# Local attention with its masks in array quadrants, row sums from ScalarE and output copies on VectorE

## The chip, the cores and the metric

The kernel runs on one core of a Trainium2 chip. TensorE (PE in the profile) multiplies matrices into PSUM, which has 8 banks of 128 partitions x 512 f32. VectorE (DVE), ScalarE (ACT) and GpSimd (POOL) work on SBUF; the first two can read PSUM too. SyncE (SP) issues the DMAs. Each engine runs its own list of instructions in order, and semaphores order them between engines. The metric is the device time of the whole program in microseconds, the median of several runs.

## The reference

Eight blocks in a row work on x (4 sequences of 512 tokens, width 256): four cross attentions and four feed-forward blocks. The change touches the third feed-forward block, which is a small transformer of its own: 6 layers, 16 heads of 64, attention within windows of 64 tokens and the window before. Cut to what matters:

```python
def local_attention(q, k, v):            # q, k, v: [b, 16, 512, 64]
    # window i of 64 queries sees the keys of windows i-1 and i
    mask = (it < jb) | (it > jb + 64) | (jb == -1)
    sim = jnp.einsum('bhwie,bhwje->bhwij', bq, bk2) * QK_SCALE
    sim = jnp.where(mask, -jnp.finfo(sim.dtype).max, sim)
    attn = jax.nn.softmax(sim, -1)
    return jnp.einsum('bhwij,bhwje->bhwie', attn, bv2)

for i in range(6):
    x = attn_layer(shift_tokens(x), Wqkv[i], q_scale[i], k_scale[i], Wo[i]) + x   # rotary tables on q and k
    x = ffn_layer(shift_tokens(x), ln_g[i], ln_b[i], W1[i], b1[i], W2[i], b2[i]) + x
```

## The kernel before

`local_transformer` does this block in 24 passes (6 layers x 4 sequences, `PASSES`). Each engine has its own function bodies, written out by hand; their order is fixed by the code. A pass has two parts.

`attention(it)` does scores to output projection of sequence `it`. `rest(it, nxt)` does the feed-forward part of `it` and, between its steps (the list of `steps`), the q, k, v projections, rotation and transposes of the next pass `nxt`; it ends with the scores, maxima and exponentials of pair 0 of `nxt`.

The attention goes by pairs of heads, p = 0 to 7, with 128 queries x 128 keys tiles, four (`NT`) to a head. On TensorE, iteration i does `scores(i + 1)`, `turn_prob(i - 1)` (eight transposes of the probabilities), `values(i - 2)` (16 products) and `project_out(i - 3, 0)`; the second half of the output projection comes at the end. `scores` first writes the mask into the PSUM bank by a matmul with the identity (L1537), and the scores (L1544) are added to it: 16 matmuls of 64 rows x 64 columns, which lie in four quadrants of the array (the row half is the head of the pair, `a2`, the column half is the window's parity). It waits for `p_ready` of the pair two before, whose banks it takes over, and in pair 0 and 4 for the last transposed keys (`turn_taken`).

For each head h VectorE does `normalise(h)`: the sum of the exponentials (L1742), its reciprocal (L1744) and the product (L1747), and then `maximum(h + 2)` (L1736). After head 2 it also splits the next pass's input into a high and a low part (`stage`, L1687 and L1707). In the last pass of a layer it multiplies the rotary tables of the next layer by the head scales after head 5 (`scale_tables`, L1683).

ScalarE does, for pair i, the 8 exponentials (L1934, each of one 128x128 tile with the negative maximum as bias), the copy of the turned probabilities out of PSUM (`take_turned`, L1944) and the copy of the output of pair i - 2 (`take_out`, L1949), for which `project_out` and the next `values` wait (`o_taken`; there is one output bank).

GpSimd splits newly loaded weights (`split_block`, L1872 and L1874): those of the feed-forward part during the attention of the first pass of a layer, the next layer's Wqkv during that of the fourth. SyncE loads them as soon as VectorE raises `tok_free` at the start of these attentions.

## Time and profile before

| | |
|---|---|
| median of 3 runs | 4636.47 us (4625.86 to 4638.9) |
| profiled execution | 4629.92 us, span 4628.1 us |
| TensorE busy | 4093.5 us, 88% of the span, 26874 matmuls |
| VectorE busy | 2817.4 us, 61% |
| ScalarE busy | 2058.3 us, 44% |
| GpSimd busy | 1222.5 us, 26% |
| mean granted TensorE clock | 0.938 of full speed |

The costliest groups of the page that the change touches are L1934 on ScalarE (434.9 us busy) and L1747, L1736 and L1742 on VectorE (309.5, 259.5 and 259.1 us). Of TensorE's idle time, 130.9 us stand ahead of L1559, the transposes of the probabilities, and were ended by L1747.

How to read it: busy time of an engine says little by itself, since all of them run at once. What an instruction group costs is read from the place where another engine waits for it, in a timeline; TensorE's ends in the profile are modelled, so steps between the starts of its groups are more exact than the groups' own lengths. A line number is that of the kernel before; in the changed kernel the same code stands some lines later.

### The profile page before, as it was taken

What the parts mean: (1) busy time and instruction counts of PE and PEld (TensorE: products, weight loads), DVE (VectorE), ACT (ScalarE), POOL (GpSimd) and SP (SyncE); (2) the same over time, 40 slices, a digit from 0 to 9 for tenths busy, and PEclk for the clock granted to TensorE, in tenths of its full rate; (3) what the DMA queues carried; (4) which work ended last, traced back from release to release, by engine and by line L of the source; (5) the groups of instructions that cost most, each with busy time, mean ns of one, the idle gap of its engine ahead of it and who ended that gap; (6) DMA issues with size and microseconds to landing.
All of it is one profiled execution on the core that took longest, in us unless ns stands there. A gap on an engine that the chain in (4) does not pass through costs nothing. (4 is left out here: it accounts for less than half of the span.)

```text
span 4628.1 us, 67765 instructions
## 1 busy us (share of the span) xinstructions
PE 4093.5 (88%) x26874; PEld 2157.1 (47%) x26874; DVE 2817.4 (61%) x4707; ACT 2058.3 (44%) x4045; POOL 1222.5 (26%) x1020
## 2 busy tenths in 40 slices
PE   7989878885899899989999889999899899997988
PEld 2544334342455555444555445444455455443543
DVE  2321347425777777777777777767777777764432
ACT  1221222122555555555555555555555556552232
POOL 0000000002422453344422453344422443330000
PEclk8999989897999999999999999999999999998899
DMA  1000000002100110011100110011100110000000
GB/s 56 1 21 0 12 19 1 19 19 58 33 13 17 49 35 17 17 38 37 33 13 17 49 35 17 17 38 38 33 13 17 49 35 17 17 17 30 0 22 19
DMA packets 70813, 114.12 MB, mean 25 GB/s; under 512 B 21676, under 2 KB 41321, under 8 KB 70249
## 3 DMA queue, kind: packets, MB, share of 16 engines
q1 hardware_dynamic: 70504, 109.85, 8.7%
q8 instruction: 214, 3.51, 0.3%
q14 instruction: 95, 0.77, 0.1%
HBM read 61.59 MB, written 4.19 MB: 14 GB/s over the span
## 5 line engine op out<-in xcount | busy, mean ns | idle before, releaser
L1856 POOL TENSOR_TENSOR l2f_by_token<-l2f_by_token,l2f_sin_part 128x512 f32<-128x512 f32 x384 | 509.0, 1329 | 1973.7 <-DVE l2f_sin_part L1728 1973.7
L41 PE MATMUL l2f_ps<-l2f_wqkv,l2f_xs 128*128 128x512 f32 x1152 | 678.3, 589 | 63.6 <-DVE l2f_sin_part L1728 36.2
L1934 ACT ACTIVATE l2f_by_token<-l2f_ps,l2f_neg_max 128x128 f32<-128x128 f32 x1536 | 434.9, 377 | 297.9 <-DVE l2f_neg_max L1736 295.5
L1862 POOL TENSOR_TENSOR l2f_by_token<-l2f_by_token,l2f_rnorm 128x512 f32<-128x512 f32 x384 | 410.4, 1100 | 209.8 <-ACT l2f_rnorm L1912 209.8
L42 PE MATMUL l2f_ps<-l2f_wqkv_low,l2f_xs 128*128 128x512 bf16 x1152 | 451.1, 392 | 0.0
L43 PE MATMUL l2f_ps<-l2f_wqkv,l2f_xs_low 128*128 128x512 bf16 x1152 | 448.7, 390 | 0.0
L1724 DVE TENSOR_TENSOR l2f_by_token<-l2f_ps,l2f_rotary 128x512 f32<-128x512 f32 x384 | 262.7, 684 | 200.1 <-ACT l2f_qk_squares L1901 196.0
L1583 PE MATMUL l2f_ps<-l2f_qT,l2f_wo 128*128 128x512 f32 x768 | 380.5, 618 | 0.0
L1559 PE MATMUL l2f_ps<-ident,l2f_by_token 128*128 128x128 f32 x1536 | 238.9, 293 | 130.9 <-DVE l2f_by_token L1747 130.4
L42 PE MATMUL l2f_ps<-l2f_lows,l2f_w 128*128 128x512 bf16 (+2 forms) x864 | 349.5, 405 | 0.0
L41 PE MATMUL l2f_ps<-l2f_xn_high,l2f_w 128*128 128x512 f32 (+1 forms) x576 | 334.9, 581 | 8.8 <-DVE l2f_lows L1803 6.1
L1901 ACT ACTIVATE l2f_qk_squares<-l2f_ps 128x512 f32<-128x512 f32 x384 | 222.4, 592 | 238.0 <-PE l2f_ps L43 237.9
L1747 DVE TENSOR_TENSOR l2f_by_token<-l2f_by_token,l2f_denominators 128x512 f32<-128x512 f32 x384 | 309.5, 806 | 13.3
L41 PEld LDWEIGHTS l2f_ps<-l2f_wqkv,l2f_xs 128*128 128x128 f32 x1152 | 219.6, 191 | 202.3 <-DVE l2f_sin_part L1728 54.4
L1736 DVE TENSOR_REDUCE l2f_neg_max<-l2f_ps 128x4 f32<-128x512 f32 x384 | 259.5, 681 | 48.1 <-PE l2f_ps L1544 48.1
L1522 PE MATMUL l2f_ps<-ident,l2f_by_token 128*128 128x128 f32 x1536 | 225.6, 274 | 60.1 <-ACT l2f_qT L1924 55.7
L1559 PEld LDWEIGHTS l2f_ps<-ident,l2f_by_token 128*128 128x128 f32 x1536 | 176.8, 147 | 203.3 <-DVE l2f_by_token L1747 133.6
L1742 DVE TENSOR_REDUCE l2f_denominators<-l2f_by_token 128x4 f32<-128x512 f32 x384 | 259.1, 675 | 5.9 <-ACT l2f_by_token L1934 5.8
L1728 DVE TENSOR_TENSOR l2f_sin_part<-l2f_ps,l2f_rotary 128x512 f32<-128x512 f32 x384 | 260.5, 678 | 0.0
L1729 DVE TENSOR_REDUCE l2f_sumsq<-l2f_qk_squares 128x8 f32<-128x512 f32 x384 | 258.7, 674 | 0.0
L1812 DVE SCALAR_TENSOR_TENSOR l2f_rstd<-l2f_ps,l2f_b,l2f_rstd 128x512 f32<-128x512 f32 x144 | 107.9, 749 | 240.4 <-ACT l2f_rstd L1986 240.4
L42 PEld LDWEIGHTS l2f_ps<-l2f_wqkv_low,l2f_xs 128*128 128x128 bf16 x1152 | 111.9, 97 | 302.3 <-issue 289.1
(425 smaller groups left out, 7428.0 us busy)
## 6 DMA issues: line engine op xcount, KB each, us to landing
l2f_v_by_window<-l2f_v_by_window SPq DMA_DIRECT2D x168, 256.0 KB, 3.1
l2f_by_token<-in_L_ffn_Wqkv SPq DMA_DIRECT2D x72, 256.0 KB, 2.7
l2f_by_token<-in_L_ffn_W SPq DMA_DIRECT2D x36, 256.0 KB, 2.7
l2f_wo<-in_L_ffn_Wo SPq DMA_DIRECT2D x6, 1024.0 KB, 5.5
l2f_rotary<-in_rotary SPq DMA_DIRECT2D x6, 512.0 KB, 3.5
x<-in_xT SPq DMA_DIRECT2D x2, 1024.0 KB, 6.5
l0f_w<-in_L_ffn_W SPq DMA_DIRECT2D x2, 1024.0 KB
l1f_weights<-in_L_ffn_w SPq DMA_DIRECT2D x2, 1024.0 KB, 6.3
```

Of the source, the lines that this page charges most:

```text
L41: pe.matmul(out, weights[0].bitcast(F32R), moving[0].bitcast(F32R), start=start, stop=False)
L42: pe.matmul(out, upper(weights[0]), moving[1], start=False, stop=False)
L43: return pe.matmul(out, weights[1], upper(moving[0]), start=False, stop=stop)
L1559: ins = pe.transpose(ps[:, 4 + a2, t * P:(t + 1) * P], prob[:, p % 2, n * P:(n + 1) * P], K.ident[:, :])
L1583: return pe.matmul(ps[:, Y_BANK[m], :], wo[:, p, m * P:(m + 1) * P], qT[:, p, :], start=p == 0, stop=p == NP - 1)
L1724: dve.tensor_tensor(to, part, cos, ALU.mult)
L1728: dve.tensor_tensor(sn, swapped, sin, ALU.mult).then_inc(qk_taken.sem, 1)
L1736: dve.tensor_reduce(negmax[:, h % 4, :], tiles, AX.X, ALU.max, negate=True).then_inc(s_max.sem, 1)
L1747: dve.tensor_tensor(tiles, tiles, r, ALU.mult).then_inc(p_norm.sem, 1)
L1856: pool.tensor_tensor(part, part, tsn[:, n % 2, :], ALU.add).then_inc(rope_ready.sem, 1)
L1862: pool.tensor_tensor(view, view, r, ALU.mult).then_inc(tok_ready.sem, 1)
L1934: ins = act.activation(prob[:, p % 2, (a2 * NT + t) * P:(a2 * NT + t + 1) * P], ps[:, h % 4, t * P:(t + 1) * P], ACT.Exp, bias=negmax[:, h ...
```

## The change

Four things change in `local_transformer`, and the constant `masks` with them.

- `scores`: each mask matmul over the full array becomes two over a quarter of it, with 64 rows of the identity and of the mask. The mask constant is laid out as the two halves side by side, repeated in both halves of the partitions, so it is twice as large.
- The exponentials write their sum over the row to `den` by the instruction's accumulator output (`accum_out`); VectorE's sum goes.
- The copy of the output of a pair moves from ScalarE to VectorE.
- `stage` moves from after head 2 to behind all heads, before the last two output copies; `scale_tables` moves behind those copies.

```diff
                 for a2 in range(2):
                     if p == 0 and a2 == 1:
                         pe.wait_ge(turn_taken.sem, turn_taken.at(it, 14))
-                    pe.matmul(ps[:, 2 * (p % 2) + a2, :], identb[:, :], masks[:, :], start=True, stop=False)
+                    rows = slice(a2 * hd, (a2 + 1) * hd)
+                    for half in range(2):
+                        pe.matmul(ps[half * W:(half + 1) * W, 2 * (p % 2) + a2, :], identb[rows, rows], masks[rows, half, :],
+                                  start=True, stop=False)
...
-                dve.tensor_reduce(den[:, h % 4, :], tiles, AX.X, ALU.add).then_inc(sum_done.sem, 1)
-                dve.wait_ge(sum_done.sem, sum_done.at(it, h + 1))
                 dve.reciprocal(den[:, h % 4, :], den[:, h % 4, :]).then_inc(rec_ready.sem, 1)
...
+            def take_out(it, p):
+
+                dve.wait_ge(o_ready.sem, o_ready.at(it, p + 1))
+                dve.tensor_copy(qT[:, p, :], ps[:, 6, :]).then_inc(o_taken.sem, 1)
...
                 for h in range(H):
-                    if h == 6 and qkv_of is not None:
-                        scale_tables(qkv_of)
                     normalise(it, h)
                     if h + 2 < H:
                         maximum(it, h + 2)
-                    if h == 2 and nxt is not None:
-
-                        dve.wait_ge(x_done.sem, x_done.at(it))
-                        stage(nxt)
+                    if h % 2 and h >= 5:
+                        take_out(it, h // 2 - 2)
+                if nxt is not None:
+
+                    dve.wait_ge(x_done.sem, x_done.at(it))
+                    stage(nxt)
+                take_out(it, NP - 2)
+                take_out(it, NP - 1)
+                if qkv_of is not None:
+                    scale_tables(qkv_of)
...
                         ins = act.activation(prob[:, p % 2, (a2 * NT + t) * P:(a2 * NT + t + 1) * P],
-                                             ps[:, h % 4, t * P:(t + 1) * P], ACT.Exp, bias=negmax[:, h % 4, t:t + 1])
+                                             ps[:, h % 4, t * P:(t + 1) * P], ACT.Exp, bias=negmax[:, h % 4, t:t + 1],
+                                             accum_out=den[:, h % 4, t:t + 1])
...
-                def take_out(p):
-
-                    act.wait_ge(o_ready.sem, o_ready.at(it, p + 1))
-                    act.activation(qT[:, p, :], ps[:, 6, :], ACT.Copy).then_inc(o_taken.sem, 1)
-
-                for i in range(1, NP + 2):
+                for i in range(1, NP + 1):
                     if i < NP:
                         exponentials(it, i)
-                    if i <= NP:
-                        take_turned(i - 1)
-                    if i >= 2:
-                        take_out(i - 2)
+                    take_turned(i - 1)
```

On TensorE, one pair in the middle of an attention, from the transposes of the probabilities (L1559) over the value products (L1574) and the output projection (L1583) to the masks and scores of the next pair. Before:

```order
L1559 MATMUL l2f_ps<-ident,l2f_by_token 128x128 x8
L1574 MATMUL l2f_ps<-l2f_sin_part,l2f_v_by_window 64x64 x16
L1583 MATMUL l2f_ps<-l2f_qT,l2f_wo 128x512
L1537 MATMUL l2f_ps<-masks,ident_bf 128x512 x2
L1544 MATMUL l2f_ps<-l2f_kT,l2f_qT 64x128 x16
```

After:

```order
L1562 MATMUL l2f_ps<-ident,l2f_by_token 128x128 x8
L1577 MATMUL l2f_ps<-l2f_sin_part,l2f_v_by_window 64x64 x16
L1586 MATMUL l2f_ps<-l2f_qT,l2f_wo 128x512
L1539 MATMUL l2f_ps<-masks,ident_bf 64x512 x4
L1547 MATMUL l2f_ps<-l2f_kT,l2f_qT 64x128 x16
```

The order stays; two masks of 128 rows have become four of 64, in the same place.

On VectorE, in a plain pass. Before, around heads 2 and 3: `by_token` holds the probabilities, `xs` the next input.

```order
L1742 TENSOR_REDUCE l2f_denominators<-l2f_by_token 128x4
L1744 RECIPROCAL l2f_denominators<-l2f_denominators 128x4
L1747 TENSOR_TENSOR l2f_by_token<-l2f_by_token,l2f_denominators 128x512
L1736 TENSOR_REDUCE l2f_neg_max<-l2f_ps 128x4
L1687 TENSOR_SCALAR l2f_xs<-x 128x512 x2
L1707 TENSOR_TENSOR l2f_xs_low<-x,l2f_xs 128x512 x2
L1742 TENSOR_REDUCE l2f_denominators<-l2f_by_token 128x4
L1744 RECIPROCAL l2f_denominators<-l2f_denominators 128x4
L1747 TENSOR_TENSOR l2f_by_token<-l2f_by_token,l2f_denominators 128x512
```

After, the end of the attention, from the last maximum (of head 15) to the sum into x (L1776):

```order
L1739 TENSOR_REDUCE l2f_neg_max<-l2f_ps 128x4
L1753 COPY l2f_qT<-l2f_ps 128x512
L1745 RECIPROCAL l2f_denominators<-l2f_denominators 128x4
L1748 TENSOR_TENSOR l2f_by_token<-l2f_by_token,l2f_denominators 128x512
L1745 RECIPROCAL l2f_denominators<-l2f_denominators 128x4
L1748 TENSOR_TENSOR l2f_by_token<-l2f_by_token,l2f_denominators 128x512
L1753 COPY l2f_qT<-l2f_ps 128x512
L1690 TENSOR_SCALAR l2f_xs<-x 128x512 x2
L1710 TENSOR_TENSOR l2f_xs_low<-x,l2f_xs 128x512 x2
L1753 COPY l2f_qT<-l2f_ps 128x512 x2
L1776 TENSOR_TENSOR x<-l2f_ps,x 128x512 x2
```

The split now stands behind the last head, with three output copies around it, and a head is a reciprocal and a product.

## Rows read from the trace of the kernel before

**Rows 1.** Table by stretch: attention of a plain, first, fourth, last pass.

```profile
core 0: us, PE busy (x) PEld busy (x) DVE busy (x) ACT busy (x) POOL busy (x), PEclk, DMA share, GB/s
1295.70:1344.10 48.40, 44.50 (x593) 28.82 (x591) 34.62 (x68) 29.22 (x77) 0.00 (x0) 0.96 0.01 2
1685.50:1739.00 53.50, 47.05 (x593) 30.58 (x591) 40.30 (x67) 29.18 (x77) 22.78 (x20) 0.90 0.15 41
2066.90:2128.10 61.20, 49.23 (x593) 32.08 (x590) 48.03 (x73) 28.93 (x76) 32.05 (x24) 0.86 0.18 53
4149.20:4194.80 45.60, 43.36 (x592) 27.51 (x589) 32.40 (x64) 28.72 (x77) 0.00 (x0) 1.00 0.01 2
```

**Rows 2.** Groups by line: line engine op tiles xcount | busy us, mean ns | idle before.

```profile
L1934 ACT ACTIVATE l2f_by_token<-l2f_ps,l2f_neg_max 128x128 f32<-128x128 f32 x1536 | 434.9, 377 | 297.9 <-DVE l2f_neg_max L1736 295.5
...
L1747 DVE TENSOR_TENSOR l2f_by_token<-l2f_by_token,l2f_denominators 128x512 f32<-128x512 f32 x384 | 309.5, 806 | 13.3
...
L1544 PEld LDWEIGHTS l2f_ps<-l2f_kT,l2f_qT 64*64 64x64 f32 x6144 | 177.8, 140 | 83.3 <-issue 83.3
...
L1949 ACT ACTIVATE l2f_qT<-l2f_ps 128x512 f32<-128x512 f32 x192 | 116.7, 608 | 92.1 <-PE l2f_ps L1574 88.3
```

**Rows 3.** TensorE's timeline, a plain pass: start, us, instruction [idle before <-releaser].

```profile
1301.83 0.60 PE L1537 MATMUL l2f_ps<-masks,ident_bf 128*128 128x512 bf16 x2 [1.12 <-ACT l2f_by_token L1934]
...
1306.31 1.08 PE L1559 MATMUL l2f_ps<-ident,l2f_by_token 128*128 128x128 f32 x4 [2.26 <-DVE l2f_by_token L1747]
...
1314.13 0.59 PE L1537 MATMUL l2f_ps<-masks,ident_bf 128*128 128x512 bf16 x2
1314.66 1.10 PE L1544 MATMUL l2f_ps<-l2f_kT,l2f_qT 64*64 64x128 f32 x32
1315.69 1.09 PE L1559 MATMUL l2f_ps<-ident,l2f_by_token 128*128 128x128 f32 x8
...
1318.76 0.59 PE L1537 MATMUL l2f_ps<-masks,ident_bf 128*128 128x512 bf16 x2
...
1340.36 3.70 PE L1583 MATMUL l2f_ps<-l2f_qT,l2f_wo 128*128 128x512 f32 x8
```

**Rows 4.** VectorE's timeline, the same pass.

```profile
1302.64 0.75 DVE L1687 TENSOR_SCALAR l2f_xs<-x 128x512 fp32r<-128x512 f32 x2
1303.43 1.29 DVE L1707 TENSOR_TENSOR l2f_xs_low<-x,l2f_xs 128x512 bf16<-128x512 f32 x2
...
1317.43 0.67 DVE L1742 TENSOR_REDUCE l2f_denominators<-l2f_by_token 128x4 f32<-128x512 f32 x1
1318.14 0.18 DVE L1744 RECIPROCAL l2f_denominators<-l2f_denominators 128x4 f32<-128x4 f32 x1
1318.35 0.69 DVE L1747 TENSOR_TENSOR l2f_by_token<-l2f_by_token,l2f_denominators 128x512 f32<-128x512 f32 x1
1318.96 0.68 DVE L1736 TENSOR_REDUCE l2f_neg_max<-l2f_ps 128x4 f32<-128x512 f32 x1
...
1344.10 1.29 DVE L1766 TENSOR_TENSOR x<-l2f_ps,x 128x512 f32<-128x512 f32 x2 [12.11 <-PE l2f_ps L1583]
```

**Rows 5.** ScalarE's timeline, the same pass.

```profile
1294.10 2.18 ACT L1934 ACTIVATE l2f_by_token<-l2f_ps,l2f_neg_max 128x128 f32<-128x128 f32 x8 [0.97 <-DVE l2f_neg_max L1736]
...
1321.45 1.02 ACT L1944 ACTIVATE l2f_qk_squares<-l2f_ps 128x1024 f32<-128x1024 f32 x1 [0.63 <-PE l2f_ps L1559]
...
1323.03 2.17 ACT L1934 ACTIVATE l2f_by_token<-l2f_ps,l2f_neg_max 128x128 f32<-128x128 f32 x8
```

**Rows 6.** Timelines: VectorE in a fourth pass and its tables alone; GpSimd's last split.

```profile
2086.22 1.35 DVE L1747 TENSOR_TENSOR l2f_by_token<-l2f_by_token,l2f_denominators 128x512 f32<-128x512 f32 x1
...
2088.10 5.65 DVE L1683 TENSOR_TENSOR l2f_rotary<-l2f_rotary,l2f_qk_scales 128x256 f32<-128x256 f32 x6
...
1095.05 1.57 DVE L1683 TENSOR_TENSOR l2f_rotary<-l2f_rotary,l2f_qk_scales 128x256 f32<-128x256 f32 x6 [3.79 <-DMA l2f_qk_scales<-in_L_ffn_k_scale]
...
2102.05 1.27 POOL L1874 TENSOR_TENSOR l2f_wqkv_low<-l2f_by_token,l2f_wqkv 128x512 bf16<-128x512 f32 x1
```

More of the change, by code:

```diff
@@ L2313, in load_constants @@
         loaded = s.sig("constants_loaded").sem
-        mask = s.sb("masks_f32", [P, T])
+        mask = s.sb("masks_f32", [P, 2, T])
         block = s.block()
@@ L2338, in _ @@
             dve.tensor_scalar(K.negident[:, :], K.ident[0:16, 0:16], -1.0, None, ALU.mult)
-            dve.tensor_copy(K.masks[:, :], mask[:, :])
+            dve.tensor_copy(K.masks[:, :, :], mask[:, :, :])
 def store_x(nc, K, out):
```

9 lines of the change are left out of this document (5 added, 4 removed).

## The prediction

> **What bounds the kernel now.** I read the stretches first [rows 1]. The changed code runs in the attention of 24 passes (the copies of L1949 are 192, eight to a pass [rows 2]). There are three sorts. A plain pass takes 48.4 us, of which TensorE is busy 44.5; there are twelve. The first pass of a layer, in which GpSimd splits the feed-forward weights, takes 53.5 (six of them); the fourth, in which it splits the next Wqkv and VectorE also scales the rotary tables, 61.2 (five; the sixth layer's is the last pass). The last pass has nothing to stage and takes 45.6 at full clock. So the same TensorE work, 43.4 us in the last pass, takes 45.6 to 61.2 depending on what VectorE has to do. The attention has the masks of pairs 1 to 7 (pair 0's lie in the rest before it); I call the start of pair k's masks mask k.
>
> Next, TensorE's timeline in a plain pass [rows 3]. From mask 5 on, 18.4 us into the pass, it is gapless: 4.63 us to mask 6 (1314.13 to 1318.76). There TensorE is the bound. Before that it waits: 1.12 for the exponentials ahead of mask 3, then 2.26 for VectorE's normalised probabilities. The whole pass has 3.9 us without TensorE work.
>
> Then VectorE's timeline [rows 4]. A head costs it sum 0.71, reciprocal 0.21, product 0.61, maximum 0.6, start to start: 2.13, 4.27 a pair against TensorE's 4.63. The split of the next input (0.75 and 1.29, 2.0 together) stands between heads, and that is the 2.26 us gap. With GpSimd running it is worse: the product has a mean of 0.806 over all 384 [rows 2], a clean one being 0.69; in the middle of a fourth pass it takes 1.35, and the six table products take 5.65 where they took 1.57 alone [rows 6].
>
> **The change, part by part.**
> 1. The sum goes: 384 reduces, 0.71 a head. The maximum and product stay. VectorE then has 0.21 + 0.61 + 0.6 = 1.42 a head, 2.85 a pair.
> 2. The output copy comes to VectorE. Its duration there is not in the trace; the maximum reads the same 128x512 from PSUM in 0.68, start to start 0.6. Bounds 0.4 and 0.7; I take 0.6. VectorE: 3.45 a pair, 0.8 below before. Beside GpSimd the product costs 0.66 more in a fourth pass. The mean says less for the others: 0.116 x 384 is 45 us, of which the fourth passes with some ten such heads hold 33, and 12 are left for the first passes, 0.2 to 0.4 a head. So VectorE needs 4.8 a pair in a fourth pass, above TensorE's pace, and about 4.1 in a first one, below it.
>  The copy adds a wait. It stands after the second maximum of a pair, about 3.5 us into the pair, and the value products end 3.4 us into it (1.04 for the scores [rows 3], the rest of a pair's 4.36 in order). Behind it is queued the next head's normalising, wanted by transposes over 2 us later. It costs nothing while VectorE has its 0.9 us of slack in a pair; in the fourth passes it is inside the 4.8.
>  In the tail, the last copy: the 3.70 us of L1583 from 1340.36 are four matmuls, and the first two of them are of pair 6, so pair 7's output is wanted only 1.85 us after its products end. A copy of 0.7 hides under that, and the one before it likewise.
> 3. ScalarE loses the 0.6 copy and gets an accumulator output on each of 1,536 exponentials. Now eight follow each other in 2.17 us of 0.37 each, so 0.257 start to start, and a pair costs 8 x 0.257 + 0.95 for the turned probabilities + 0.5 = 3.5 [rows 5]. No row shows an accumulator output. Lower bound 0. Upper bound a further exponential without overlap, 0.377 [rows 2]. The nearest thing is an instruction without elements: the 1024-element copy takes 1.02 to 1.04 and the 512 one 0.6 [rows 2, 5], so 128 elements are 0.11 and an overlapped instruction without them is 0.15. I take 0.10, between free and that: 0.36 an exponential, 2.9 + 0.95 = 3.85 a pair. Both ends are kept below.
> 4. The masks. Two full-array matmuls take 0.53 to the first score (1314.13 to 1314.66), the sixteen 64x64 scores behind them 1.03 for 128 columns each. An f32 matmul of 512 columns over the full array takes 0.92 (3.70 for four), so 0.23 for 128; a score takes 0.064, so 3.6 run at a time. Four masks of 64 rows and columns in the same four quadrants, each 0.22 alone, should take about 0.27: 0.26 less a pair. If each ran alone they would take 0.88, 0.35 more than now; these are the ends (+0.35, -0.3).
>  A word against this: the Trainium skill, TensorEngine Tiling (Array Packing), Restrictions, says that column tiling turns fast weight load off, so four loads of 64 columns would replace two fast ones. The trace has the quadrant loads of the scores at 0.140 us each [rows 2], and they pass beside the matmuls. By the rule, with the loads bare, four times 0.14 are 0.56 and the masks gain nothing: 45 us less gain than my sum. The trace speaks for the first reading.
> 5. Input split and tables go behind the heads. In the tail VectorE waits 12.1 us before L1766 [rows 4]. The split fits between two copies, also at double length beside GpSimd. The tables then start when GpSimd's last split has ended (2102.05 + 1.27 is 37 us into that pass [rows 6]), so they cost 1.57, done before the attention ends.
> 6. The mask constant is twice as long (256 KB more at the start, where nothing runs beside the load): between 0 and 3 us, I take 1.5.
>
> The second rule that speaks against is in VectorE: DVE Perf Modes, the section on the TRN2 errata: from PSUM to SBUF VectorE takes (120 + 512)/0.96 = 658 ns and ScalarE (172 + 512)/1.2 = 570. The trace agrees on ScalarE, 0.608. By it the copy costs 0.09 more on VectorE; off the path it changes the sum by nothing.
>
> **The sum for a plain pass**, from its start. The first eight exponentials start 1.6 before it (1294.10) and now take 2.9: to 1.4. Two copies like L1949's, 0.5 each start to start, follow: 2.4. Head 2: to 4.0; head 3: 5.5. Mask 3 at 5.5, where it was 6.1 (1301.83). Turned copy 0.95, heads 4 and 5, 2.9: mask 4 at 9.45. From here ScalarE's 3.85 and VectorE's 3.45 are below TensorE's 4.63 - 0.27 = 4.36: mask 5 at 13.8 against 18.4. Masks 5, 6 and 7 save 0.27 each. Gain 4.6 + 0.8 = 5.4, of which I count 5.2, for a pass of 43.2.
>  First pass: the heads ahead of mask 5 come later beside GpSimd, 1.1 us over plain: 44.3, gain 9.2. Fourth pass: 4.8 from about head 2 to the last, seven pairs of 0.44 over TensorE's pace and 1.3 at their start, 4.4 over plain, and 1 for an interval at half clock: 48.6, gain 12.6. Last pass: the same 43.2, gain 2.4.
>  12 x 5.2 + 6 x 9.2 + 5 x 12.6 + 2.4 = 183. Masks of pair 0, which lie in the rest: 24 x 0.15 = 4. Start: -1.5. Total 185. The profiled execution took 4629.9, span 4628.1; minus 185 is 4445. The median of the runs, 4636.5, lies 6.5 above: **4451**.
>
> **The rivals.**
> - Clock. The granted clock was 0.96 in the plain pass, with its gap of 2.26, 0.86 in the fourth, and 1.00 in the last, which has no split in it [rows 1, 3]. 0.04 x 48.4 is 1.9 us of TensorE's work at its lower level, 1.2 instead of 2.4 GHz. After the change mask 3 has a gap near 1.7 us ahead. If that lowers the clock once a pass as the longer one did, 1.9 us each come back: 46, so 4497.
> - ScalarE becomes the bound. At 0.25 more an exponential (0.51), a pair is 5.0: mask 5 at 17.7, mask 7 at 27.7, plain passes gain nothing; first ones 5, fourth ones 12.5: 92 gained, 4545.
> - **Slower**: the accumulator at the upper end, 0.377 more. Mask 7 waits for the 48 exponentials of heads 0 to 11, so 0.12 on top of the last case is 5.8 a pass, 139 in all: 4684. It decides from 0.33 more (0.08 x 48 x 24 = 92). [...] Against: nothing else in the trace of this kernel is that slow per issue.
> - Masks one at a time: 0.35 more instead of 0.26 less, 8 x 24 x 0.61 = 117: 4568.
>
> **How the numbers follow.** Main case 0.60, own range 4422 to 4478 (the accumulator between 0 and 0.15 moves mask 4, which 24 exponentials stand ahead of, by 2.4 us down and 1.2 up a pass, of which the gaps hold about half). Clock 0.13. ScalarE the bound 0.13, masks 0.04, slower 0.07, and 0.03 for an accumulator so near 0.33 that the two cancel. Below 0.3%, 14 us, a measurement of this kernel can't be told from no change. Faster 0.60 + 0.13 + 0.13 + 0.04 = 0.90, same 0.03, slower 0.07. The range goes from 4420 to 4545: main, clock, and the ScalarE case, 0.17 left out.
>
> **What would show it.** No L1742 group; eight exponentials in about 2.9 instead of 2.17 us; VectorE's copy at about 0.68; the step from mask to first score about 0.27 instead of 0.53, and mask to mask 4.36; no gap above 2 us in a plain pass, PEclk 1.00 there; attention stretches of about 43, 44 and 49 us; L1766 idle ahead still several us, the tables in 1.6. I am wrong if ScalarE is busy without a break in the attention and TensorE waits for it at the masks, if the masks take 0.5 or more, or if the clock stays at 0.96 or lower.

## The result, and the profile after

The changed kernel took 4403.87 us (median of 4 runs, 4395.61 to 4406.95) against 4635.0 us before (4 runs, 4625.86 to 4638.9). The ratio is 0.9501, interval 0.9482 to 0.952. It is faster, as forecast, but by 231 us where 184 were forecast, and 16 us below the lower end of the range. The profiled execution took 4395.61 us, span 4393.8, at a mean granted clock of 0.956.

The table by stretch shows the attention of a plain, a first, a fourth and the last pass, as [rows 1] did. Its columns: length, then busy time and number of instructions of each engine, the granted clock, the DMA share.

```profile
core 0: us, PE busy (x) PEld busy (x) DVE busy (x) ACT busy (x) POOL busy (x), PEclk, DMA share, GB/s
1282.50:1324.70 42.20, 40.40 (x606) 27.49 (x605) 29.27 (x59) 29.41 (x130) 0.00 (x0) 1.00 0.01 2
1644.50:1687.30 42.80, 40.54 (x606) 27.51 (x605) 32.56 (x59) 29.59 (x130) 24.99 (x20) 1.00 0.19 51
2003.30:2047.40 44.10, 40.87 (x606) 27.49 (x605) 38.88 (x65) 30.06 (x130) 33.33 (x24) 1.00 0.25 73
3918.80:3961.00 42.20, 40.40 (x605) 27.30 (x604) 27.30 (x55) 29.39 (x130) 0.00 (x0) 1.00 0.01 2
```

The four lengths, 48.4, 53.5, 61.2 and 45.6 before, now lie within 2 us of each other, the clock is full in all of them, and TensorE is busy 93 to 96% of each. I forecast 43.2, 44.3, 48.6 and 43.2. The attention of all 24 passes together went from 1252.5 to 1028.3 us. That sum (24 stretches like these, each from the masks of pair 1 to the last output product) is used below beside the times: 224 of the 234 us by which the span fell are in it. Not all of a plain pass's gain need be the waits that the change removed: before, nine of the twelve took 48.3 us at clock 0.96 and one 48.20 at 0.93, but one took 47.57 at 1.00 and one 47.55 at 0.96; their mean is 48.2.

The groups that answer to [rows 2]; the last column is the idle time ahead.

```profile
L1944 ACT ACTIVATE l2f_by_token<-l2f_ps,l2f_neg_max 128x128 f32<-128x128 f32 x1536 | 547.3, 415 | 33.5 <-DVE l2f_neg_max L1739 33.5
L1944 ACT ACTIVATION_READ_ACCUMULATOR l2f_by_token<-l2f_ps,l2f_neg_max 128x1 f32 x1536 | 379.0, 255 | 0.0
L1748 DVE TENSOR_TENSOR l2f_by_token<-l2f_by_token,l2f_denominators 128x512 f32<-128x512 f32 x384 | 317.6, 827 | 13.2
L1753 DVE COPY l2f_qT<-l2f_ps 128x512 f32<-128x512 f32 x192 | 130.9, 682 | 130.6 <-PE l2f_ps L1577 130.6
L1539 PEld LDWEIGHTS l2f_ps<-masks,ident_bf 64*64 64x64 bf16 x768 | 24.1, 103 | 137.7 <-ACT l2f_by_token L1944 67.9 <-issue 53.0 <-ACT l2f_kT L1934 16.8
```

The accumulator is an instruction of its own, 255 ns by the group, one behind each exponential. VectorE's copy has a mean of 0.682 us. The sum's group is gone.

TensorE's timeline of the plain pass (start, us, instruction, idle before):

```profile
1282.52 0.41 PE L1539 MATMUL l2f_ps<-masks,ident_bf 64*64 64x512 bf16 x4
1282.76 1.04 PE L1547 MATMUL l2f_ps<-l2f_kT,l2f_qT 64*64 64x128 f32 x32
...
1287.58 0.41 PE L1539 MATMUL l2f_ps<-masks,ident_bf 64*64 64x512 bf16 x4 [1.48 <-ACT l2f_by_token L1944]
...
1291.28 0.41 PE L1539 MATMUL l2f_ps<-masks,ident_bf 64*64 64x512 bf16 x4 [0.32 <-ACT l2f_by_token L1944]
...
1295.66 0.41 PE L1539 MATMUL l2f_ps<-masks,ident_bf 64*64 64x512 bf16 x4
...
1300.04 0.41 PE L1539 MATMUL l2f_ps<-masks,ident_bf 64*64 64x512 bf16 x4
```

The 2.26 us gap of [rows 3] is gone. Two waits are left, both for exponentials: mask 3 is 5.06 us into the pass, mask 4 is 8.76, mask 5 is 13.14, and mask to mask is then 4.38. From mask to first score it is 0.24.

ScalarE in the same pass, around the turned copy ahead of mask 4:

```profile
1286.72 0.36 ACT L1944 ACTIVATE l2f_by_token<-l2f_ps,l2f_neg_max 128x128 f32<-128x128 f32 x1
1286.97 0.21 ACT L1944 ACTIVATION_READ_ACCUMULATOR l2f_by_token<-l2f_ps,l2f_neg_max 128x1 f32 x1
1287.06 0.37 ACT L1944 ACTIVATE l2f_by_token<-l2f_ps,l2f_neg_max 128x128 f32<-128x128 f32 x1
...
1287.40 1.03 ACT L1955 ACTIVATE l2f_qk_squares<-l2f_ps 128x1024 f32<-128x1024 f32 x1
1288.31 0.39 ACT L1944 ACTIVATE l2f_by_token<-l2f_ps,l2f_neg_max 128x128 f32<-128x128 f32 x1
```

An exponential starts 0.34 us after the one before (1286.72 to 1287.06) where it was 0.257: the accumulator costs 0.09 of the path, not its 0.255. A pair costs 8 x 0.345 + 0.91 = 3.7.

VectorE in the fourth pass, one pair and then the end of the attention:

```profile
2018.51 0.67 DVE L1753 COPY l2f_qT<-l2f_ps 128x512 f32<-128x512 f32 x1
2019.11 0.16 DVE L1745 RECIPROCAL l2f_denominators<-l2f_denominators 128x4 f32<-128x4 f32 x1
2019.31 1.37 DVE L1748 TENSOR_TENSOR l2f_by_token<-l2f_by_token,l2f_denominators 128x512 f32<-128x512 f32 x1
2020.60 0.68 DVE L1739 TENSOR_REDUCE l2f_neg_max<-l2f_ps 128x4 f32<-128x512 f32 x1
2021.20 0.16 DVE L1745 RECIPROCAL l2f_denominators<-l2f_denominators 128x4 f32<-128x4 f32 x1
2021.39 0.96 DVE L1748 TENSOR_TENSOR l2f_by_token<-l2f_by_token,l2f_denominators 128x512 f32<-128x512 f32 x1
2022.27 0.68 DVE L1739 TENSOR_REDUCE l2f_neg_max<-l2f_ps 128x4 f32<-128x512 f32 x1
2022.87 0.67 DVE L1753 COPY l2f_qT<-l2f_ps 128x512 f32<-128x512 f32 x1
...
2031.49 0.67 DVE L1753 COPY l2f_qT<-l2f_ps 128x512 f32<-128x512 f32 x1
...
2035.73 2.07 DVE L1690 TENSOR_SCALAR l2f_xs<-x 128x512 fp32r<-128x512 f32 x2
2037.83 3.10 DVE L1710 TENSOR_TENSOR l2f_xs_low<-x,l2f_xs 128x512 bf16<-128x512 f32 x2
...
2044.41 1.56 DVE L1686 TENSOR_TENSOR l2f_rotary<-l2f_rotary,l2f_qk_scales 128x256 f32<-128x256 f32 x6
```

VectorE works without a break, and from copy to copy it needs (2031.49 - 2018.51) / 3 = 4.33 us a pair, just below TensorE's 4.38. I had forecast 4.8. The split of the input still takes 5.2 us beside GpSimd instead of 2.0, but nobody waits for it there, and the tables take 1.56 where they took 5.65 [rows 6].

This pass is 1.8 us longer than the plain one. TensorE's timeline shows the waits that the plain pass does not have:

```profile
2015.09 1.15 PE L1577 MATMUL l2f_ps<-l2f_sin_part,l2f_v_by_window 128*64 128x64 f32 x32 [0.63 <-DVE l2f_qT L1753]
...
2031.02 0.66 PE L1562 MATMUL l2f_ps<-ident,l2f_by_token 128*128 128x128 f32 x4 [0.16 <-DVE l2f_by_token L1748]
2032.31 1.15 PE L1577 MATMUL l2f_ps<-l2f_sin_part,l2f_v_by_window 128*64 128x64 f32 x32 [0.63 <-DVE l2f_qT L1753]
```

The value products wait twice for VectorE's output copy: for the first copy, which is queued behind the long products of heads 4 and 5 (mask 5 comes at 13.9 and not 13.1), and in the last round. That round has no masks and scores, so TensorE needs 3.1 us for it in the plain pass (1305.62 to 1308.69, from transposes to transposes), and VectorE is late for it though it keeps up with 4.38.

### The profile page after: what moved, and what is told of

The parts are those of the page before. It is cut to its first block and busy times, and to the rows that moved or that the text cites. A ratio compares the mean times of both kernels' runs of the same rounds, so it can differ in the third digit from the quotient of the medians.

```text
span 4393.8 us, 69685 instructions
## 1 busy us (share of the span) xinstructions
PE 3966.3 (90%) x27258; PEld 2110.3 (48%) x27258; DVE 2659.9 (61%) x4515; ACT 2073.1 (47%) x5389; POOL 1238.0 (28%) x1020
## 5 line engine op out<-in xcount | busy, mean ns | idle before, releaser
L1944 ACT ACTIVATE l2f_by_token<-l2f_ps,l2f_neg_max 128x128 f32<-128x128 f32 x1536 | 547.3, 415 | 33.5 <-DVE l2f_neg_max L1739 33.5
L1944 ACT ACTIVATION_READ_ACCUMULATOR l2f_by_token<-l2f_ps,l2f_neg_max 128x1 f32 x1536 | 379.0, 255 | 0.0
L1522 PE MATMUL l2f_ps<-ident,l2f_by_token 128*128 128x128 f32 x1536 | 228.6, 277 | 60.0 <-ACT l2f_qT L1934 55.6
L1522 PEld LDWEIGHTS l2f_ps<-ident,l2f_by_token 128*128 128x128 f32 x1536 | 186.8, 142 | 141.3 <-issue 76.7
L43 PE MATMUL l2f_ps<-l2f_xn_high,l2f_w_low 128*128 128x512 bf16 (+1 forms) x576 | 229.4, 398 | 0.0
```

What stands on the lines that cost most here:

```text
L43: return pe.matmul(out, weights[1], upper(moving[0]), start=False, stop=stop)
L1522: ins = pe.transpose(ps[:, bank, c * P:(c + 1) * P], qk_tok[:, t % 2, u * BANK + c * P:u * BANK + (c + 1) * P], K.ident[:, :])
L1944: ins = act.activation(prob[:, p % 2, (a2 * NT + t) * P:(a2 * NT + t + 1) * P], ps[:, h % 4, t * P:(t + 1) * P], ACT.Exp, bias=negmax[:, h ...
```

## The experiments

In all of them the time is compared with the kernel before on the same chip. "Against the changed kernel" means the difference of the two ratios times 4630; the two were not timed side by side, and their intervals together leave 11 to 13 us of it uncertain. The sum over the 24 attentions comes from the profiled execution and is steadier: within an execution the plain passes repeat to 0.03 us, except in the kernel before, with and without GpSimd thinned (47.6 to 48.4), and in moves alone (45.6 to 46.0).

| kernel | ratio, interval | against before, us | attention sum | plain, mean | first, mean | fourth, mean |
|---|---|---|---|---|---|---|
| before | 1 | 0 | 1252.5 | 48.2 | 53.8 | 61.2 |
| masks alone | 0.9971, 0.9956 to 0.9987 | -13 | 1242.1 | 47.5 | 54.0 | 60.6 |
| sums alone | 0.9785, 0.9758 to 0.9813 | -100 | 1143.2 | 45.0 | 49.4 | 52.5 |
| moves alone | 0.979, 0.976 to 0.9819 | -97 | 1150.4 | 45.6 | 49.3 | 52.2 |
| copy alone | 1.0114, 1.0078 to 1.0149 | +53 | 1315.9 | 50.7 | 57.2 | 63.2 |
| sums and moves | 0.9532, 0.9511 to 0.9553 | -217 | 1049.6 | 43.7 | 43.9 | 43.7 |
| changed | 0.9501, 0.9482 to 0.952 | -231 | 1028.3 | 42.2 | 43.1 | 44.2 |
| changed, full masks | 0.9551, 0.9538 to 0.9564 | -208 | 1055.6 | 43.7 | 44.3 | 44.5 |
| changed, VectorE sums | 0.993, 0.9915 to 0.9945 | -32 | 1216.0 | 48.6 | 52.4 | 54.0 |
| changed, split after head 2 | 0.9648, 0.9628 to 0.9668 | -163 | 1102.6 | 43.6 | 48.0 | 49.8 |
| changed, tables ahead of head 6 | 0.9574, 0.9556 to 0.9592 | -197 | 1059.5 | 42.2 | 42.8 | 50.7 |
| changed, copies on ScalarE | 0.9491, 0.9477 to 0.9504 | -236 | 1024.6 | 42.5 | 42.9 | 42.9 |
| changed, first six copies on ScalarE | 0.9481, 0.9467 to 0.9496 | -240 | 1025.8 | 42.6 | 43.0 | 42.8 |
| changed, copies by sort of pass | 0.9479, 0.9463 to 0.9496 | -241 | 1022.0 | 42.2 | 43.1 | 42.9 |
| before, GpSimd thinned | 0.9874, 0.9852 to 0.9897 | -58 | 1191.6 | 48.2 | 53.8 | 49.1 |
| changed, GpSimd thinned | 0.9506, 0.9491 to 0.9521 | -229 | 1018.4 | 42.2 | 43.1 | 42.2 |

**Theory.** The time is TensorE's path; a part of the change is worth what it takes off the waits on that path, so its worth depends on the others. The rival: each part has its own price, as my sum had it, with 4.8 us a pair for VectorE beside GpSimd. First each part alone.

**Masks alone.** The edit, in the kernel before (the constant is laid out to match):

```diff
-                    pe.matmul(ps[:, 2 * (p % 2) + a2, :], identb[:, :], masks[:, :], start=True, stop=False)
+                    rows = slice(a2 * hd, (a2 + 1) * hd)
+                    for half in range(2):
+                        pe.matmul(ps[half * W:(half + 1) * W, 2 * (p % 2) + a2, :], identb[rows, rows], masks[rows, half, :],
+                                  start=True, stop=False)
```

> The kernel before with the masks in quadrants, nothing else. Theory A (a part saves only where TensorE is not already waiting for another engine): before mask 5 of a pass TensorE waits for VectorE anyway, so only masks 5 to 7, part of mask 4, and those of pair 0 in the rest save their 0.29 us (0.53 to 0.24, as in the changed kernel): about 1.2 us a pass, 29 in all, so about 4606 against 4635; still less in the fourth passes. Theory B (each saving counts): 8 masks x 24 passes x 0.29 = 55, so 4580.

Measured: 4615.14 us, 13 less by the ratio, and 10 less in the attention sum; below even the 29 of theory A, and far from 55. The plain pass gained 0.7 us on average (48.2 to 47.5), where I had 1.2. The six first passes gained nothing and the fourth ones 0.6: there TensorE waits for VectorE nearly all the time. Theory A holds in kind, not in size: its gain for the plain pass was too large, and I had counted it for all passes.

**Sums alone.** In the kernel before:

```diff
-                dve.tensor_reduce(den[:, h % 4, :], tiles, AX.X, ALU.add).then_inc(sum_done.sem, 1)
-                dve.wait_ge(sum_done.sem, sum_done.at(it, h + 1))
...
-                                             ps[:, h % 4, t * P:(t + 1) * P], ACT.Exp, bias=negmax[:, h % 4, t:t + 1])
+                                             ps[:, h % 4, t * P:(t + 1) * P], ACT.Exp, bias=negmax[:, h % 4, t:t + 1],
+                                             accum_out=den[:, h % 4, t:t + 1])
```

> The kernel before with the row sums from the accumulator output of the exponentials and VectorE's sum left away, nothing else. Theory A: VectorE 1.42 us a head where it was 2.13, ScalarE eight exponentials in 2.8 instead of 2.17 and still the output copy: 4.45 us a pair, just below TensorE's 4.63. The input split still stands between heads. Plain pass 1 to 2 us shorter, first pass 3, fourth 7 to 8: 70 in all, 4565. Theory B (VectorE's load is nearly all of the gain, where its work stands matters little): 150 of the 231 us, 4485. Theory C (ScalarE's longer exponentials and its copy become the bound of a pair): under 30 us gained.

Measured: 4527.34, 100 less; attention 109 less, of which the plain passes 3.2 each, the first 4.4, the fourth 8.6. Theory A's 70 was too small in the plain passes (1 to 2 forecast), theory C is out: where ScalarE works without a break it takes 4.1 us a pair, its copy included (its turned copies start at 1300.20 and 1304.32), below TensorE's 4.63.

**Moves alone.** In the kernel before, `stage` and `scale_tables` behind the heads:

```diff
                 for h in range(H):
-                    if h == 6 and qkv_of is not None:
-                        scale_tables(qkv_of)
                     normalise(it, h)
                     if h + 2 < H:
                         maximum(it, h + 2)
-                    if h == 2 and nxt is not None:
-                        dve.wait_ge(x_done.sem, x_done.at(it))
-                        stage(nxt)
+                if nxt is not None:
+                    dve.wait_ge(x_done.sem, x_done.at(it))
+                    stage(nxt)
+                if qkv_of is not None:
+                    scale_tables(qkv_of)
```

> The kernel before with the input split and the tables behind the heads, nothing else. Theory A: plain passes become like the last pass was (45.6 us, full clock): 2.8 x 12 = 34; the first ones save the same and the length by which the split was stretched beside GpSimd, 5.5 x 6 = 33; the fourth also the 5.65 us of tables in the middle, 10.5 x 5 = 52: 119 in all, 4516. Theory B (the split's gap only moves, since VectorE's 4.27 us a pair leave it no slack to catch up): under 50 us gained, 4590.

Measured: 4529.02, 97 less, attention 102 less. The plain pass became the last pass of before, 45.56 us, as theory A said. The first passes gained 4.5 (5.5 forecast) and the fourth 9.0 (10.5).

```profile
1291.00:1336.60 45.60, 43.41 (x593) 27.74 (x591) 34.40 (x67) 28.76 (x77) 0.00 (x0) 1.00 0.01 2
2039.80:2092.00 52.20, 45.66 (x593) 28.60 (x590) 42.45 (x73) 29.06 (x77) 31.27 (x24) 0.97 0.20 62
```

These two rows of the table by stretch (plain, fourth) show what is left: VectorE is busy 42.45 of 52.2 us in the fourth pass, and its masks are 5.36 us apart there. 4.27 clean and 1.09 for GpSimd, not the 1.32 of my forecast.

**Copy alone.** In the kernel before, `take_out` from ScalarE's loop into VectorE's, behind every second head from head 5 on.

```diff
+                    if h % 2 and h >= 5:
+                        take_out(it, h // 2 - 2)
...
+                take_out(it, NP - 2)
+                take_out(it, NP - 1)
```

> The kernel before with VectorE copying the outputs of a pair, nothing else. Theory A: VectorE 4.27 + 0.6 = 4.87 us a pair, above TensorE's 4.63: 0.24 x 7 in a plain pass and 0.6 x 7 in passes beside GpSimd, where it is the bound already; less the 0.6 that ScalarE loses: plain +1.7, first and fourth +3: 20 + 33 = about 50 slower, 4685. Theory B (the copy lies in waits that VectorE has anyway): within 10 us of before.

Measured: 4677.18, 53 more (attention 63 more), the 50 of theory A. With its sums VectorE has 4.86 us a pair against TensorE's 4.63.

So three parts gain and one loses. Now the other way: each part undone in the changed kernel.

**Full masks in the changed kernel.** The masks' edit reversed.

```diff
-                    rows = slice(a2 * hd, (a2 + 1) * hd)
-                    for half in range(2):
-                        pe.matmul(ps[half * W:(half + 1) * W, 2 * (p % 2) + a2, :], identb[rows, rows], masks[rows, half, :],
-                                  start=True, stop=False)
+                    pe.matmul(ps[:, 2 * (p % 2) + a2, :], identb[:, :], masks[:, :], start=True, stop=False)
```

> The changed kernel with the masks as full-array matmuls again. Theory A (a part saves where TensorE does not wait): in the changed kernel masks 4 to 7 and pair 0's are on the path, 5 x 0.29 = 1.4 us a pass, 35 in all; mask 3 and the ones ahead fall into waits for the exponentials: 4404 + 35 = 4439. Theory B (each counts): 8 x 24 x 0.29 = 55, 4459. Theory C (the quadrant masks only win what a gap elsewhere gives back): under 10.

Measured: 4421.78, 23 above the changed kernel, attention 27 more: 1.45 in a plain pass, as theory A, but 0.3 in a fourth one. There VectorE's 4.33 us a pair are just below 4.38, so a faster TensorE finds VectorE late again. The same masks are worth 10 us in the kernel before and 27 here.

**VectorE sums in the changed kernel.** The sums' edit reversed.

```diff
+                dve.tensor_reduce(den[:, h % 4, :], tiles, AX.X, ALU.add).then_inc(sum_done.sem, 1)
+                dve.wait_ge(sum_done.sem, sum_done.at(it, h + 1))
...
-                                             accum_out=den[:, h % 4, t:t + 1])
```

> The changed kernel with VectorE's sum again, the accumulator output left away. Theory A: VectorE has 0.71 x 2 + 3.45 = 4.87 us a pair against TensorE's 4.38, 0.49 x 7 = 3.4 in a plain pass; in first and fourth passes the products beside GpSimd add 0.5 each, so 5.8 a pair and about 9 us: 12 x 3.4 + 11 x 8 + 3 = 130 slower, 4534. Theory B (the sums are not on the path once split and tables are moved): under 40 slower.

Measured: 4597.9, 199 more (attention 188), above the 130 of theory A. TensorE's timeline of a plain pass shows how:

```profile
1307.90 0.66 PE L1562 MATMUL l2f_ps<-ident,l2f_by_token 128*128 128x128 f32 x4 [0.62 <-DVE l2f_by_token L1750]
1309.19 1.15 PE L1577 MATMUL l2f_ps<-l2f_sin_part,l2f_v_by_window 128*64 128x64 f32 x32 [0.63 <-DVE l2f_qT L1755]
...
1314.05 1.15 PE L1577 MATMUL l2f_ps<-l2f_qk_squares,l2f_v_by_window 128*64 128x64 f32 x32 [0.42 <-DVE l2f_qT L1755]
...
1318.91 1.15 PE L1577 MATMUL l2f_ps<-l2f_sin_part,l2f_v_by_window 128*64 128x64 f32 x32 [0.42 <-DVE l2f_qT L1755]
```

The pace is 4.86 us a pair (1314.05 to 1318.91), my 4.87. But I multiplied only the pace: mask 3 comes 0.9 us later too, 3 us are lost by mask 5, and the last heads end so late that the tail is 2.35 us longer. Here the wait that the copy adds is real: the value products wait for L1755, the output copy queued behind the heads. It costs something as soon as VectorE has no slack.

**Split after head 2, in the changed kernel.**

```diff
+                    if h == 2 and nxt is not None:
+                        dve.wait_ge(x_done.sem, x_done.at(it))
+                        stage(nxt)
...
-                if nxt is not None:
-
-                    dve.wait_ge(x_done.sem, x_done.at(it))
-                    stage(nxt)
```

> The changed kernel with the input split after head 2 again, tables still behind the heads. Theory A: the split's 2.0 us stand ahead of head 3, on the way to mask 3 or the value products of pair 1; VectorE has only 0.9 us of slack a pair afterwards, so most of it is paid: plain +1.5 to 2, first and fourth +4 (double length beside GpSimd) and the clock at 0.96: 12 x 2 + 11 x 4 = 68 slower, 4472. Theory B (with 1.42 us a head VectorE catches up before TensorE wants it): under 20 slower.

Measured: 4464.36, 68 more, theory A's figure, but made up differently: 1.4 in a plain pass, 4.9 in a first, 5.6 in a fourth.

```profile
1284.00:1327.60 43.60, 40.64 (x606) 27.46 (x605) 29.27 (x59) 29.54 (x130) 0.00 (x0) 1.00 0.01 2
2015.00:2064.70 49.70, 43.22 (x607) 29.62 (x605) 36.38 (x65) 29.82 (x130) 33.48 (x24) 0.93 0.22 65
```

In the plain pass the clock stays full, though TensorE has a gap of 1.07 us ahead of the transposes and one of 0.40 ahead of mask 4; in the fourth it is 0.93, and the busy time of TensorE for the same matmuls rises from 40.87 to 43.22.

**Tables ahead of head 6, in the changed kernel.**

```diff
+                    if h == 6 and qkv_of is not None:
+                        scale_tables(qkv_of)
...
-                if qkv_of is not None:
-                    scale_tables(qkv_of)
```

> The changed kernel with the rotary tables scaled ahead of head 6 again. It touches the five fourth passes alone. Theory A: 5.6 us of tables beside GpSimd stand on VectorE ahead of head 6; 0.9 us of slack a pair takes little of it before TensorE runs dry: about 5 us a fourth pass, 25 in all, 4429. Theory B (the slack of 0.9 a pair absorbs it, as VectorE's whole load is no longer near the bound): under 5 us. Nothing changes in plain and first passes by either.

Measured: 4433.28, 34 more, attention 31 more: 6.6 us in each fourth pass, 5 forecast, and nothing in the plain ones: theory A.

**Copies on ScalarE, in the changed kernel.**

```diff
-                    if h % 2 and h >= 5:
-                        take_out(it, h // 2 - 2)
...
-                for i in range(1, NP + 1):
+                for i in range(1, NP + 2):
...
+                    if i >= 2:
+                        take_out(i - 2)
```

> The changed kernel with ScalarE copying the outputs again. Theory A: ScalarE has 2.8 + 0.95 + 0.6 = 4.35 us a pair against TensorE's 4.38: just at it, VectorE 0.6 freer; mask 4 would come about 0.6 later in a plain pass, and the fourth pass gains some: between -5 and +15 us, middle +8, 4412. Theory B (the copy had to leave ScalarE for the accumulator to pay): over 40 slower, since any pair over TensorE's pace is paid seven times. Theory C (VectorE's copy holds up the products beside GpSimd): 10 or more faster.

Measured: 4392.1, no slower than the changed kernel (5 less, within the uncertainty). In the attention sum it is 3.7 us less: 0.33 more in each plain pass, 1.3 less in each fourth, and in the fourth pass shown here both of TensorE's waits for the copy are gone.

```profile
1285.90:1328.50 42.60, 40.69 (x606) 27.39 (x605) 24.17 (x51) 33.30 (x138) 0.00 (x0) 1.00 0.01 2
2003.10:2045.80 42.70, 40.72 (x606) 27.32 (x605) 34.94 (x57) 33.32 (x137) 33.47 (x24) 1.00 0.26 76
```

So of the four parts the copy is the one that the change did not need. Once the sum is off VectorE, both engines can carry it: ScalarE with 4.1 us a pair, VectorE with 3.45 (4.33 beside GpSimd).

**The first six copies on ScalarE, the last two on VectorE.** Where do the 0.33 us lie?

```diff
-                    if h % 2 and h >= 5:
-                        take_out(it, h // 2 - 2)
...
+                    if 2 <= i < NP:
+                        take_out(i - 2)
```

> The changed kernel with the outputs of pairs 0 to 5 copied by ScalarE and only those of pairs 6 and 7 by VectorE. With all copies on ScalarE the passes beside GpSimd took 42.6 and 42.8 where the changed kernel has 42.8 and 44.1, and the plain ones 42.55 against 42.22, with the same masks up to 21.89, so those 0.33 us lie behind mask 7, in the last copies. Theory A: this version has the better of both, plain 42.22, first 42.3, fourth 42.5: 5 x 1.6 + 6 x 0.6 = 12 us below the changed kernel, 4392, and 5 to 6 below the one with all copies on ScalarE. Theory B (the 0.33 us come from ScalarE's copies of the earlier pairs, which push its last exponentials): plain passes stay at 42.5, no better than all copies on ScalarE.

Measured: 4387.55, but the plain passes took 42.60: theory B. One row of TensorE's timeline in a plain pass, late in the attention, shows the place:

```profile
1301.14 1.10 PE L1562 MATMUL l2f_ps<-ident,l2f_by_token 128*128 128x128 f32 x8 [0.15 <-ACT l2f_sin_part L1953]
```

The transposes wait for the turned copy of the pair before. They start 26.54 us into the pass, 0.37 later than in the changed kernel, which is the whole difference. Two of ScalarE's turned copies in the same pass:

```profile
1299.68 1.40 ACT L1953 ACTIVATE l2f_sin_part<-l2f_ps 128x1024 f32<-128x1024 f32 x1
...
1303.81 1.48 ACT L1953 ACTIVATE l2f_qk_squares<-l2f_ps 128x1024 f32<-128x1024 f32 x1
```

ScalarE needs 4.13 us a pair without a break. It does not fall behind TensorE's 4.38, but it started late (the exponentials ahead of mask 4) and has not caught up by the last round, which is shorter for want of masks and scores. With VectorE copying it needs 3.6 a pair and is there in time.

**Copies by sort of pass.** ScalarE copies in the eleven passes in which GpSimd splits, VectorE in the rest.

```diff
+        def pool_splits(it):
+
+            return it % B == 0 or it % B == B - 1 and it < PASSES - 1
...
-                    if h % 2 and h >= 5:
+                    if h % 2 and h >= 5 and not pool_splits(it):
                         take_out(it, h // 2 - 2)
```

> The changed kernel, but with ScalarE copying the outputs in the eleven passes in which GpSimd splits weights, VectorE in the other thirteen. Theory A (VectorE's copy costs only where GpSimd takes its time too, and ScalarE's copy costs 0.33 in every pass): plain 42.22 as in the changed kernel, first about 42.8 and fourth 42.9 as with all copies on ScalarE: attention 506.6 + 257.3 + 214.3 + 42.2 = 1020.4 against 1028.3, so 8 us below the changed kernel, 4396, and 4 below all copies on ScalarE. Theory B (what decides is noise in the rest of the pass, not the copy): the attention sums differ by under 3 us.

Measured: ratio 0.9479, attention 1022.0 (1020.4 forecast): theory A. It is the smallest attention sum of the kernels that compute everything, 6.3 us below the changed one. The time, 4395.6 against 4636.54 before, is 10 us better than the changed kernel by the ratios, but the intervals of the three versions and the changed kernel overlap, so only the attention sum carries that order.

**GpSimd thinned, before and changed.** What does GpSimd's work cost?

```diff
+                if block[0] == "L2_ffn_Wqkv":
+                    columns = slice(columns.start, columns.start + 8)
```

> The kernel before, with GpSimd splitting only 8 columns of each block of the next layer's Wqkv (so layers 2 to 6 compute mostly with layer 1's Wqkv): in the fourth passes GpSimd is nearly idle, all else is as it was. Theory A (a fourth pass is a plain one plus the clean 1.57 us of tables, and its other 11 us are the shared work of VectorE and GpSimd): the five fourth passes go from 61.1 to about 50.3, 54 us in all, 4575. Theory B (the tables and the split of the input cost it wherever they stand, GpSimd or not): under 25 us gained.

> The changed kernel with the same cut (GpSimd splits 8 columns of each block of the next Wqkv). Theory A (in the changed kernel GpSimd's work costs a fourth pass 1.8 us, the distance of 44.1 to a plain 42.2, since VectorE has slack to take it): fourth passes 42.3, 9 us in all, 4395. Theory B (my step of the prediction: 0.66 more a product, 4.8 us a pair, 5.4 us a fourth pass): it would give 27 back, 4377. Theory C (the 1.8 us are the tables at the end, not GpSimd): under 3 us.

Measured before: 4569.53, 58 less, attention 61 less: theory A. The fourth pass took 49.1 us; I expected 50.3. Measured in the changed kernel: attention 9.9 us less, fourth passes 42.2, as long as a plain one:

```profile
1996.90:2039.10 42.20, 40.40 (x606) 27.48 (x605) 30.75 (x65) 29.41 (x130) 6.17 (x24) 1.00 0.24 77
```

Theory A. (Its time, 4398.63, shows nothing of 10 us: below what the times resolve.) GpSimd's splits cost 12.1 us of a fourth pass before and 2.0 in the changed kernel. The loads of the weights are not the cause: they run beside this pass at 77 GB/s, as in the changed kernel (73). The tables cost nothing at the end. My prediction had 5.4.

**Sums and moves, without masks and copy.** The two edits above together, in the kernel before.

```diff
-                    if h == 2 and nxt is not None:
-                        dve.wait_ge(x_done.sem, x_done.at(it))
-                        stage(nxt)
...
+                                             accum_out=den[:, h % 4, t:t + 1])
```

> The kernel before with two parts of the change: row sums from the accumulator and the input split and tables behind the heads; full masks, copies on ScalarE. Alone the two gave 100 and 97 us. Theory A (they overlap: each removes part of VectorE's same excess over TensorE's pace, and the pace of 4.63 us a pair is a floor for both): less than the sum 197, about 180. Theory B (they add): 197. Theory C (they help each other, since either alone leaves fourth and first passes bound by VectorE): the version with quadrant masks too gave 238, less the 23 that the masks are worth in the changed kernel: 215, so 4415.

Measured: 4414.8, 217 less, which is theory C's 215. But the attention sum says otherwise: 109.3 and 102.1 alone, 202.9 together, 8.5 less than their sum. By sort of pass, alone and together: plain 3.2 + 2.5 against 4.5 (they overlap); first 4.4 + 4.5 against 9.9 (they help each other); fourth 8.6 + 9.0 against 17.5 (they add). So none of the three theories holds everywhere. The 20 us by which the times exceed 197 are no more than the three intervals leave open; in the profiled executions it is 9.5 us, and the last section shows where they lie.

```profile
2009.60:2053.30 43.70, 42.53 (x593) 27.80 (x591) 33.97 (x57) 33.64 (x138) 33.94 (x24) 1.00 0.26 74
```

This fourth pass is as long as the plain one, 43.7, with GpSimd busy 33.94 us beside it: at 4.63 us a pair and without the copy, VectorE's slack covers all of GpSimd's share.

## Why the prediction was wrong, step by step

The direction held, and none of the rivals came. In the plain passes the mechanism held and a size was off; in the fourth ones VectorE was on the other side of TensorE's pace than forecast. The parts of the miss lie all on one side:

| term | forecast gain | measured |
|---|---|---|
| 12 plain passes | 62.4 | 71.6 |
| 6 first | 55.2 | 64.3 |
| 5 fourth | 63 | 84.9 |
| last pass | 2.4 | 3.3 |
| between the attentions | 4 | 7.1 |
| start | -1.5 | 2.4 |

With 0.6 us behind the last attention these gains add up to 49 us more than forecast. 24 of them are a plain pass that came out 1.0 us too long, since every attention is built on it (24 x 0.98). 17 are the distance of a fourth pass to a plain one, 5.4 forecast and 2.0 measured: 12 for VectorE's pair and 5 for the half-clock interval. 8 lie outside the attentions.

- **The step that failed in kind: "VectorE needs 4.8 a pair in a fourth pass".** It makes 12 us. I took the excess of one product, 1.35 - 0.69 = 0.66, for all of them, and split the 45 us that the group's mean showed into 33 for the fourth passes (ten such heads each) and 12 for the first. The table by stretch for that line alone shows the split directly. Before, plain, first and fourth pass:

```profile
1295.70:1344.10 48.40, 11.07 (x16) 0.96 0.01 2
1685.50:1739.00 53.50, 14.15 (x16) 0.90 0.15 41
2066.90:2128.10 61.20, 16.07 (x16) 0.86 0.18 53
```

 5 x 5.0 = 25 for the fourth passes and 6 x 3.1 = 18 for the first, so 0.31 a product of a fourth pass on average and not 0.66 in ten of them. After, the same line in a fourth pass:

```profile
2003.30:2047.40 44.10, 16.87 (x16) 1.00 0.25 73
```

 5.8 us over a plain pass, some 0.9 in each of the pairs it overlaps, which makes VectorE's pair 4.33, below TensorE's pace where I had it above. On that side of the pace the excess costs 2.0 us a pass (shown by thinning GpSimd), not 4.4, and it is paid in the two waits for the copy shown above and not in every pair. The half-clock interval that I added, 1 us more, did not come: clock 1.00.
- **The step that failed in size: the sum for a plain pass** (43.2 forecast, 42.2 measured), the largest part of the miss. Mask 3 came at 5.06 (5.5 forecast), mask 4 at 8.76 (9.45), mask 5 at 13.14 (13.8). Eight exponentials take 2.76 and not 2.9, the turned copy 0.91, and the 24 exponentials ahead of mask 4 are on the path. I had the term itself, 0.10 against 0.09, nearly right, and rounded up at every step: my own terms (-1.6, 2.9, 1.0, twice 1.45, 0.95, 2.9) give 9.05 for mask 4 and not 9.45. Behind mask 5 the pass gained 0.85, 0.8 forecast. The rest is the 0.2 that I held back when I counted 5.2 of 5.4, and rounding.
- **First passes**: the same 1.0, and 0.2 of the 1.1 that I gave to GpSimd (the mean is 43.1, 0.9 above a plain pass).
- **Outside the attentions** the forecast was 2.5 and the gain 10, but little of it is the change. Of the 7.1 between them some 5 are three long stretches fewer (12 for 15, last section); the stretches of the shorter kind went from 76.27 to 76.20 us, so the masks of pair 0 are worth 0.07 a pass and not 0.15. The start, before the first attention, took 1154 to 1166 us in the sixteen profiled executions, so the 2.4 there can't be told from chance, and what the larger constant costs is not shown.
- **Accumulator**: 0.10 forecast, 0.09 measured, far from the upper end 0.377. Right, and so ScalarE's 3.85 a pair (3.7 measured) is no bound.
- **Masks**: 0.27 forecast, 0.24 measured; mask to mask 4.36 forecast, 4.38. Right. I had cited the Trainium skill, TensorEngine Tiling (Array Packing), Restrictions, by which column tiling turns fast weight load off. With four bare loads the step would have stayed at 0.56. Loads of half the columns take 0.103 us (the L1539 group above), and the full ones took 0.099 before:

```profile
L1537 PEld LDWEIGHTS l2f_ps<-masks,ident_bf 128*128 128x128 bf16 x384 | 32.1, 99 | 104.4 <-issue 46.0 <-ACT l2f_by_token L1934 33.9 <-ACT l2f_kT L1924 21.9
```

 So per column they are slower, in agreement with the page; but four masks pass in a step of 0.24, less than four loads of 0.103 one after the other, so the loads hide beside each other or the matmuls.
- **Copy**: duration 0.68 and "costs nothing" right in a plain pass (0.33 less than on ScalarE there). In the fourth passes it costs 1.3 us each, in the whole attention 3.7 more than leaving it. That I took all four parts for gains was the prediction's blind spot; its sum of them was not wrong for it.
- **Split and tables**: as forecast, the tables 1.56 and off the path. The expectation that they cost 1.57 before GpSimd is counted was wrong: the thinned fourth pass takes 0.9 more than a plain one.
- **Clock rival**: refuted for plain passes: with a gap of 1.48 us ahead of mask 3 the clock is 1.00 in each. Nor does the lower clock explain the fourth passes before: they took 61.1 to 61.3 us at 0.83 to 0.89, in no order of the clock.
- **The range**: its lower end, 4420, came from the accumulator alone. The cost beside GpSimd was the larger unknown; had I bounded it from both sides, as 0.31 to 0.66 a product, the fourth passes alone would have put the end some 22 us lower (5 x 4.4). The chances left out of the range add up to 0.14, not the 0.17 stated.

## What to carry to other kernels

What a part of a change is worth is read from the pace of the stage: a load on a helper engine costs little just below the pace of the engine that bounds the stage and is paid in every round just above it, so the estimate of that load, and on which side it falls, needs the mean over the stage and not one row. What a helper just below the pace still costs is read at the first round, where it starts late, and at rounds that are shorter than the others. Where an engine shares something with another, ask the table by stretch for the one line that suffers, in each sort of pass. When variants differ by less than 1%, compare the sums of the stretches that the edit touches, not the total times.
